# The weight setup of a fused adaLN block: Wv Wo in three fp32r products, its low halves spread over two engines

## The chip, the cores and the metric

One Trainium2 chip, all 8 cores, one batch element (2048 rows of 512) on each; every core computes the shared weights for itself. The metric is the device time in microseconds of the slowest core.

## The reference, cut to what matters

```python
mod = (silu(c) @ wmod).reshape(B, 6, 1, -1)
sa, ca, ga, sb, cb, gb = (mod[:, i] for i in range(6))       # ga, gb: magnitude at least 0.25
h = layernorm(x) * (1 + ca) + sa
q, k, v = h @ Wq + bq, h @ Wk + bk, h @ Wv + bv
# windows of 128 rows every 64 rows; scale 32 ** -0.5
out = average_over_windows(softmax(q_w @ k_w.T * scale) @ v_w)
x = x + ga * (out @ Wo + bo)
h = layernorm(x) * (1 + cb) + sb
x = x + gb * (h @ (W + up_aux @ lora_up @ lora_down @ down_aux).T + b)
```

The attention uses one product over all 512 channels, so the kernel folds the weights: scores need only M = Wq Wk^T, and values and output only Wv Wo.

## The kernel before, in words

A core holds its 16 row tiles of 128x512 in `x_sb`. Every product of activations runs in fp32r, on values split into a high half (ScalarE copies the fp32 value into an fp32r tile, `high`, L612) and a low half (the fp32 value minus the high half, `low`, VectorE L823 or GpSimd L1179); `three` (L319) makes high x high, high x low and low x high. Each engine has its own instruction list, written out by hand, and semaphores tie them.

The setup, in TensorE's order (L377 to L438): a few products that only keep it busy; M from the four row pieces of Wq and Wk (L381); the bias products into banks v and y (L399); then Wv Wo, `value_weights(j)` (L351) for piece j = 0 to 3, each of four 128-row blocks n into the banks o, s, v, y. Pieces 0 and 1 (`SPLIT_VO = 2`) are plain fp32 products straight from the staged weights `vo_raw` (L364); pieces 2 and 3 go through `three` from the halves in `uT` (L367). Between the pieces stand: transposes of the normalised tiles 0 to 3 (`transpose_n1`, L325), transposes of the bias rows into columns (L412), the sum `kap` of the row constants (L424), the lora_down product (L429), and the transposes that make rows of the gate and of z (`row_from`, L344). Then 21 steps s begin (L514) at s = -3: the projection of step s makes part s + 3 of u = M h (`project`, L452); scores, softmax, values, output and feed-forward follow some steps behind.

ScalarE (L672 to L738) makes the high halves of Wq and Wk (`split_qk`), repeats bias columns (L686), splits M (L692), copies the bias rows out (L694, L696), normalises tiles 0 and 1, makes the high halves of pieces 2 and 3 of Wv Wo (L699), and then takes each tile through its affine step (`modulate`: four 128x128 steps on the transposed tile, scale 1 + ca, bias sa, L622) and its high half (L635). VectorE (L960 to L1032) makes low halves of Wq and Wk, the modulation sums (`modulation(kind)`, L898: four 128x512 products with the silu row, each with a sum, once the rows of that kind have landed), the statistics of tiles 0 to 3 and 4 to 7 (`group_variances`, L849), the low halves of M (`low_m`), normalises tiles 2 and 3 (L939), makes the low halves of pieces 2 and 3 of Wv Wo (L945), the bias columns and z (L993 to L1007), the low halves of the tiles (`low_h1`) and the gate (`gates`). GpSimd takes the power -0.5 of the variances (L1210) and, later, the low halves of the feed-forward weights and row additions.

SP issues nearly all DMAs in one order (L258 to L315): Wq and Wk, the CA rows of wmod, x tiles 0 to 3, piece 0 of Wv Wo, the SA rows, pieces 1 to 3, the lora columns, down_aux, GA, x tiles 4 to 7, GB, up_aux, CB, SB, W. Pieces of Wv Wo land where those of Wq and Wk were, so each waits for the low halves of the piece of Wq and Wk that it replaces (L270, L271). The x tiles 8, 10, 12 and 14 share their places with small tensors (`Z_REP`, `LORA_UP`, `GB_ROW`, `UP`, L136) and land last.

In the steps before the first scores (s = -3 to -1) VectorE makes the four CB products and adds one to them; the four SB products stand in step 0 behind the weighting of tile 0's probabilities (L1147).

## Time and profile before

| what | us |
| --- | --- |
| runs shown | 270.51, 270.25, 253.13 |
| their median | 270.25 |
| the profiled execution | 253.27 |
| its span, slowest core (6) | 251.5 |
| spans of the eight cores | 249.3 to 251.5 |

The profile is of one execution and of its slowest core. A span runs from the first to the last instruction; the time of an execution is longer by what lies around it. PE is TensorE, PEld its weight loads, DVE VectorE, ACT ScalarE, POOL GpSimd, SP the queue that issues DMAs. An arrow in brackets names what ended the idle time in front of an instruction.

### The profile page before, as it was taken

Reading aid. Unit: us, or ns where it says so; the run is one execution under the profiler, and the core shown is the slowest. Engines: PE = TensorE matmul, PEld = TensorE weight load, DVE = VectorE, ACT = ScalarE, POOL = GpSimd, SP = SyncE. Lnnn points to the kernel's source line nnn. Section 1 sums busy time; section 2 is a strip of 40 time slices with the busy share of each in tenths; the row PEclk is TensorE's granted clock in tenths of the full one; section 3 lists DMA queues with packets and bytes.
Section 4 is the critical chain, followed back from the end, with each engine's and each line's share of the span. In section 5 each row is a group of like instructions: output and inputs, shape, how many; then the busy total and the mean of one; then the engine's idle time right before and its main releaser. Section 6 shows DMA issues by size and latency. Waiting matters only on the chain.

```text
span 251.5 us, 3829 instructions; the slowest of 8 cores (249.3 to 251.5 us)
## 1 busy us (share of the span) xinstructions
PE 243.2 (97%) x1238; PEld 198.8 (79%) x1238; DVE 194.7 (77%) x508; ACT 153.1 (61%) x402; POOL 77.3 (31%) x83
## 2 busy tenths in 40 slices
PE   7999979999998999999999999999999999999995
PEld 7787548678686888888888888888888888888874
DVE  2289879999899998888869696858476667876765
ACT  5364597899576877475949494934434356355441
POOL 2021000005963973224404040504042231442220
PEclk9999999999999999999999999999999999999999
DMA  6999999920450011000110101010101010110012
GB/s 153 254 320 333 272 333 317 301 68 11 105 148 1 0 42 46 20 23 0 46 42 0 42 3 42 1 44 1 42 0 44 0 42 0 42 46 35 7 44 83
DMA packets 10967, 21.06 MB, mean 84 GB/s; under 512 B 1326, under 2 KB 1838, under 8 KB 10948
## 3 DMA queue, kind: packets, MB, share of 16 engines
q1 hardware_dynamic: 10660, 20.82, 26.4%
q8 instruction: 10, 0.16, 0.3%
q14 instruction: 9, 0.07, 0.1%
q10 hardware_dynamic: 288, 0.01, 0.1%
HBM read 16.63 MB, written 4.19 MB: 83 GB/s over the span
## 4 chain that ended last, share of the span: by engine, by line
PE 65%; DVE 18%; DMA 10%; issue 2%; SPq 2%; ACT 1%; POOL 0%; DVEq 0%; ACTq 0%
DMA mod_rows<-wmodT 7%; PE bank_o L321 5%; PE bank_o L323 5%; PE bank_o L322 5%; PE bank_v L321 5%; PE bank_v L322 5%; PE bank_v L323 5%; DMA x_sb<-wq_wk 4%; DVE mod_rows L902 3%; PE bank_t L511 3%; PE bank_y L321 3%; PE bank_s L323 3%; PE bank_y L323 3%; PE bank_s L321 3%; PE bank_s L322 3%; PE bank_y L322 3%
## 5 line engine op out<-in xcount | busy, mean ns | idle before, releaser
L622 ACT ACTIVATE bank_t<-bank_t,modc 128x128 f32<-128x128 f32 x108 | 39.9, 434 | 0.5 <-PE bank_t L511 0.3
L1250 POOL TENSOR_TENSOR x_sb<-x_sb,r_row 128x512 f32<-128x512 f32 x16 | 20.7, 1294 | 48.4 <-DVE kap L1090 48.3
L806 ACT ACTIVATE soft<-bank_s,neg_max 64x128 f32<-64x128 f32 x64 | 22.7, 357 | 19.3 <-DVE neg_max L1120 19.1
L321 PE MATMUL bank_v<-vo_w,hT 128*128 128x512 f32 x68 | 27.1, 398 | 0.0
L322 PE MATMUL bank_v<-vo_w,hT 128*128 128x512 f32 x68 | 26.6, 391 | 0.0
L323 PE MATMUL bank_v<-vo_w,hT 128*128 128x512 f32 x68 | 26.5, 390 | 0.0
L613 ACT ACTIVATE pT<-bank_s 128x256 fp32r<-128x256 f32 x16 | 6.1, 383 | 32.2 <-PE bank_s L545 32.2
L321 PE MATMUL bank_o<-ff_w,h2T 128*128 128x512 f32 x60 | 23.8, 397 | 0.1
L323 PE MATMUL bank_o<-ff_w,h2T 128*128 128x512 f32 x60 | 23.4, 390 | 0.0
L322 PE MATMUL bank_o<-ff_w,h2T 128*128 128x512 f32 x60 | 23.3, 389 | 0.0
L1255 POOL TENSOR_TENSOR x_sb<-x_sb,r_row 128x512 f32<-128x512 f32 x16 | 20.6, 1290 | 4.4 <-DVE n L1154 4.4
L321 PE MATMUL bank_s<-hT,uT 128*128 128x256 f32 x64 | 18.2, 285 | 0.0
L323 PE MATMUL bank_s<-hT,uT 128*128 128x256 f32 x64 | 18.1, 283 | 0.0
L322 PE MATMUL bank_s<-hT,uT 128*128 128x256 f32 x64 | 18.1, 282 | 0.0
L1184 POOL TENSOR_TENSOR rstd<-ve,minus_half 128x1 f32<-128x1 f32 x8 | 5.0, 620 | 37.8 <-DVE ve L832 37.7
L824 DVE TENSOR_TENSOR uT<-x_sb,uT 128x512 fp32r<-128x512 f32 (+1 forms) x13 | 8.0, 648 | 10.4 <-ACT uT L613 10.4
L1259 POOL TENSOR_TENSOR rstd<-ve,minus_half 128x1 f32<-128x1 f32 x16 | 9.3, 584 | 21.6 <-DVE ve L832 21.6
L323 PEld LDWEIGHTS bank_v<-vo_w,hT 128*128 128x128 f32 x68 | 12.8, 188 | 2.8
L1090 DVE CUSTOM_DVE_ANT_0 junk<-x_sb,z_row,kap 128x512 f32<-128x512 f32 x16 | 14.8, 926 | 0.0
L321 PEld LDWEIGHTS bank_v<-vo_w,hT 128*128 128x128 f32 x68 | 12.8, 188 | 2.4 <-issue 0.2
L322 PEld LDWEIGHTS bank_v<-vo_w,hT 128*128 128x128 f32 x68 | 12.8, 189 | 2.3 <-issue 0.2
L824 DVE TENSOR_TENSOR pT<-bank_s,pT 128x256 fp32r<-128x256 f32 x16 | 6.8, 423 | 9.5 <-ACT pT L613 9.5
(267 smaller groups left out, 697.0 us busy)
## 6 DMA issues: line engine op xcount, KB each, us to landing
x_sb<-x SPq DMA_DIRECT2D x16, 256.0 KB, 8.4
out<-x_sb SPq DMA_DIRECT2D x15, 256.0 KB, 2.0
stage<-wmodT SPq DMA_DIRECT2D x3, 1024.0 KB, 13.2
mod_rows<-wmodT SPq DMA_DIRECT2D x3, 1024.0 KB, 15.1
x_sb<-wv_wo SPq DMA_DIRECT2D x4, 512.0 KB, 14.9
x_sb<-wq_wk SPq DMA_DIRECT2D x2, 512.0 KB, 9.2
stage<-wT SPq DMA_DIRECT2D x1, 1024.0 KB, 12.5
x_sb<-wq_wk SPq DMA_DIRECT2D x3, 256.0 KB, 3.6
```

The costliest lines, as they stand in the source:

```text
L321: pe.matmul(o, left(HI), right(HI), start=start, stop=False)
L322: pe.matmul(o, left(HI), right(LO), start=False, stop=False)
L323: return pe.matmul(o, left(LO), right(HI), start=False, stop=stop)
L511: last = pe.transpose(t2_bank(t, k, copy)[:, chunk(k)], n2[:, chunk(k)], ident[:])
L622: last = act.activation(bank[:, chunk(k)], bank[:, chunk(k)], ACT.Identity, bias=modc[:, bias, k:k + 1], scale=modc[:, scale, k:k + 1])
L806: last = act.activation(dst[rows, keys], scores[rows, keys], ACT.Exp, bias=neg_max[rows, half + w:half + w + 1], accum_out=sums[rows, w:w ...
L824: dve.tensor_tensor(dst, src, high.bitcast(F32), ALU.subtract).then_inc(made, 1)
L902: dve.tensor_tensor_reduce(src[:, k, :], src[:, k, :], silu_row[:], 1.0, 0.0, ALU.mult, ALU.add, modc[:, kind, k:k + 1]).then_inc(mod_made, 1)
L1090: dve.tensor_tensor_reduce(junk[:], x_sb[:, t, :], z_row[:], rstd1[:, t:t + 1], kap_0[:, t:t + 1], ALU.mult, ALU.add, kap[:, t:t + 1]).the ...
L1250: pool.tensor_tensor(xt, xt, r1_row[:], ALU.add).then_inc(r1_added, 1)
L1255: pool.tensor_tensor(xt, xt, r2_row[:], ALU.add).then_inc(r2_added, 1)
L1259: pool.tensor_tensor(rstd2[:], ve2[:], minus_half[:, 0:1], ALU.pow).then_inc(rstd2_made, 1)
```

## The change

- All four pieces of Wv Wo are made by `three`. ScalarE makes the high halves of all of them: piece 0 between the first and the second split of M, piece 1 behind the last, 2 and 3 further on. The low halves of pieces 0, 2 and 3 are GpSimd's, those of piece 1 VectorE's. The halves of pieces 0 and 1 lie in the free columns of `hT` that tiles 4 to 7 take later (`vo_half`).
- SP issues x tiles 0 to 3 ahead of CA, and pieces 0 and 1 of Wv Wo ahead of CA and SA.
- VectorE does the statistics of tiles 0 to 3 and the low halves of M ahead of CA, and no longer normalises tiles 2 and 3 (ScalarE does). It applies the affine step of tile 1, in place of ScalarE.
- The half of piece 2 that makes banks o and s moves ahead of the lora_down product; the lora_up product moves ahead of the transpose of tile 4. Repeats of bias columns on ScalarE move forward, that of bv back.
- The CB products are GpSimd's, in step -2; ScalarE sums them (three in step 0, one in step 1) and adds one. The SB products are split: two in step -2, one in step 0 before tile 0's weights, one behind. The splits of the second and third part of u come a step earlier. Tile 3's low half stands ahead of the second group's statistics.
- x tiles 10 and 14 trade the small tensor that they share a place with.

Cut to its core:

```diff
-SPLIT_VO = 2
+EARLY_VO = 2
+        def vo_half(w, j, which):
+            if j < EARLY_VO:
+                return hT[:, w, 2 * j + which, HALF + GROUP * P:HALF + RING * P]
+            return uT[:, w, which, j, :]
-        Z_REP, LORA_UP, GB_ROW, UP = range(RING, N, 2)
+        Z_REP, UP, GB_ROW, LORA_UP = range(RING, N, 2)
@@ SP
-                load_mod(CA)
                 for t in range(GROUP):
                     load_x(t)
...
-                load_vo(0)
+                for j in range(EARLY_VO):
+                    load_vo(j)
+                load_mod(CA)
                 load_mod(SA)
-                for j in range(1, CH):
+                for j in range(EARLY_VO, CH):
                     load_vo(j)
@@ TensorE
                 def value_weights(j, blocks=(2, 0, 1, 3)):
-                    if j < SPLIT_VO:
-                        pe.wait_ge(in_vo[j], 16)
+                    if j == 1:
+                        pe.wait_ge(vo1_lo, 2)
                     else:
-                        pe.wait_ge(vo_lo, 2 * (j - SPLIT_VO + 1))
+                        pe.wait_ge(vo_lo, 2 * max(j, 1))
...
-                        if j < SPLIT_VO:
-                            last = pe.matmul(vo_banks[n][:], vo_raw[:, j, 0, chunk(n)], vo_raw[:, j, 1, :],
-                                             start=j == 0, stop=False)
-                        else:
-                            last = three(vo_banks[n][:], lambda w: uT[:, w, 0, j, chunk(n)],
-                                         lambda w: uT[:, w, 1, j, :], False, j == CH - 1)
+                        last = three(vo_banks[n][:], lambda w: vo_half(w, j, 0)[:, chunk(n)],
+                                     lambda w: vo_half(w, j, 1), j == 0, j == CH - 1)
...
+                value_weights(2, (2, 0))
                 pe.wait_ge(h1_lo, 1)
...
-                value_weights(2, (2, 0))
+                value_weights(2, (1, 3))
                 transpose_n1(3)
-                value_weights(2, (1, 3))
@@ ScalarE
                 for n in range(CH):
                     act.wait_ge(m_made, n + 1)
                     act.activation(m_w[:, HI, n, :], m_banks[n][:], ACT.Copy, scale=SCALE).then_inc(m_hi, 1)
+                    if n == 0:
+                        high_vo(0)
+                high_vo(1)
                 act.wait_ge(z_made, 1)
                 high(z_parts, bank_v[:], z_taken)
+                normalise1(0)
+                normalise1(1)
                 act.wait_ge(ub_made, 1)
                 high(ub_parts, bank_y[:], ub_taken)
-                normalise1(0)
-                normalise1(1)
-                for j in range(SPLIT_VO, CH):
-                    act.wait_ge(in_vo[j], 16)
-                    for w in range(2):
-                        high(uT[:, HI, w, j, :], vo_raw[:, j, w, :], vo_hi)
-                for t in range(GROUP - 1):
-                    modulate1(t)
+                normalise1(2)
+                normalise1(3)
+                high_vo(2)
+                modulate1(0)
+                high_vo(3)
+                act.wait_ge(h1_made_1, CH)
+                high(hT[:, HI, :, slot(1)], as_cols(t1_bank(1)[:]), h1_hi)
+                modulate1(2)
...
+                def sum_cb(part):
+                    for k in part:
+                        src = mod_home[CB][:, k, :]
+                        act.wait_ge(cb_product, k + 1)
+                        act.activation(src, src, ACT.Copy, accum_out=modc[:, CB, k:k + 1]).then_inc(cb_summed, 1)
@@ VectorE
+                group_variances(0)
+                low_m(0)
+                group_shift(0)
+                for n in range(1, CH):
+                    low_m(n)
+                low_vo_1()
                 dve.wait_ge(silu_taken, 1)
                 modulation(CA)
                 add_one(CA)
-                low_m(0)
-                group_variances(0)
-                for n in range(1, CH):
-                    low_m(n)
-                group_shift(0)
                 modulation(SA)
-                for j in range(SPLIT_VO, CH):
-                    normalise1(j)
-                    low_vo(j)
...
+                dve.wait_ge(t1_made, 2)
+                for k in range(CH):
+                    part = t1_bank(1)[:, chunk(k)]
+                    dve.tensor_scalar(part, part, modc[:, CA, k:k + 1], modc[:, SA, k:k + 1], ALU.mult,
+                                      ALU.add).then_inc(h1_made_1, 1)
                 low_h1(0)
@@ GpSimd
+                    if g == 0:
+                        for j in (0, 2, 3):
+                            for which in range(2):
+                                pool.wait_ge(vo_hi, 2 * j + which + 1)
+                                low(vo_half(LO, j, which), vo_raw[:, j, which, :],
+                                    vo_half(HI, j, which)).then_inc(vo_lo, 1)
...
+                    if s == -2:
+                        pool.wait_ge(in_mod[CB], 16)
+                        pool.wait_ge(silu_taken, 1)
+                        pool.wait_ge(gate_step, 8)
+                        for k in range(CH):
+                            src = mod_home[CB][:, k, :]
+                            pool.tensor_tensor(src, src, silu_row[:], ALU.mult).then_inc(cb_product, 1)
```

## Rows read from the trace of the kernel before

**Rows 1.** The page: its head and part 1, the busiest engines

```profile
span 251.5 us, 3829 instructions; the slowest of 8 cores (249.3 to 251.5 us)
...
PE 243.2 (97%) x1238; PEld 198.8 (79%) x1238; DVE 194.7 (77%) x508; ACT 153.1 (61%) x402; POOL 77.3 (31%) x83
...
```

**Rows 2.** Busy time in stretches: length, PE, PEld, DVE, ACT, POOL, clock, DMA, GB/s

```profile
...
19.50:42.20 22.70, 21.23 (x100) 14.20 (x100) 19.19 (x54) 15.77 (x35) 1.03 (x1) 1.00 1.00 312
...
93.00:240.00 147.00, 147.00 (x776) 124.49 (x775) 111.67 (x286) 85.31 (x248) 44.50 (x45) 1.00 0.07 24
...
```

**Rows 3.** Waits of PE in the whole run: line, releaser, us, times, longest

```profile
...
PE bank_s L545 <- DVE soft L1145: 0.8, 1, 0.8
PE bank_t L341 <- DVE bias_products L996: 0.6, 1, 0.6
...
PE bank_t L429 <- DVE hT L824: 0.5, 1, 0.5
...
```

**Rows 4.** PE in order of time: start, us, line, what, count, idle before

```profile
...
23.16 1.02 PE L364 MATMUL bank_o<-x_sb 128*128 128x512 f32 x2
...
26.60 0.60 PE L341 MATMUL bank_t<-ident,n 128*128 128x128 f32 x4
...
38.74 0.39 PE L321 MATMUL bank_o<-uT 128*128 128x512 f32 x1
...
41.47 0.60 PE L348 MATMUL bank_u<-ident,r_row 128*128 128x128 f32 x4
...
42.26 0.48 PE L321 MATMUL bank_x<-hT,m_w 128*128 128x512 f32 x1
...
```

**Rows 5.** DVE in order of time, before 22 us

```profile
...
16.61 0.69 DVE L902 CUSTOM_DVE_ANT_0 stage<-stage,r_row 128x512 f32<-128x512 f32 x1 [1.01 <-DMA stage<-wmodT]
...
19.86 2.46 DVE L856 BATCH_NORM_STATS2 stats<-x_sb 128x6 f32<-128x512 f32 x4
...
```

**Rows 6.** DVE in order of time, 25 to 68 us

```profile
...
25.16 0.69 DVE L902 CUSTOM_DVE_ANT_0 stage<-stage,r_row 128x512 f32<-128x512 f32 x1 [0.42 <-DMA stage<-wmodT]
...
35.43 0.69 DVE L902 CUSTOM_DVE_ANT_0 mod_rows<-mod_rows,r_row 128x512 f32<-128x512 f32 x1 [1.42 <-DMA mod_rows<-wmodT]
...
38.60 0.17 DVE L915 TENSOR_SCALAR sign_c<-modc 128x4 f32<-128x4 f32 x1
...
66.34 1.40 DVE L1145 SCALAR_TENSOR_TENSOR soft<-soft,weights 128x256 f32<-128x256 f32 x1
67.67 1.77 DVE L902 CUSTOM_DVE_ANT_0 mod_rows<-mod_rows,r_row 128x512 f32<-128x512 f32 x1
...
```

**Rows 7.** The DMA of Wv Wo piece 1: its issue and its landing

```profile
...
L272 SPq DMA_DIRECT2D x_sb<-wv_wo x1: 2321/2321/2321, 10.8 to 10.8; - x1
...
DMA to landing us min/median/max: 15.6/15.6/15.6
...
```

**Rows 8.** ACT in order of time, 17 to 64 us

```profile
...
17.70 0.60 ACT L692 ACTIVATE m_w<-bank_s 128x512 fp32r<-128x512 f32 x1 [2.31 <-PE bank_s L323]
...
28.73 1.15 ACT L613 ACTIVATE uT<-x_sb 128x512 fp32r<-128x512 f32 x2 [2.44 <-DMA x_sb<-wv_wo]
...
31.19 1.46 ACT L622 ACTIVATE bank_t<-bank_t,modc 128x128 f32<-128x128 f32 x4
...
44.77 1.52 ACT L650 ACTIVATE n<-x_sb,shift,rstd 128x512 f32<-128x512 f32 x2 [1.58 <-DVE shift L883]
...
63.85 0.36 ACT L806 ACTIVATE soft<-bank_s,neg_max 64x128 f32<-64x128 f32 x1 [0.55 <-DVE neg_max L1120]
...
```

**Rows 9.** POOL in order of time, from 65 us

```profile
...
64.88 4.01 POOL L1188 TENSOR_TENSOR stage<-stage,x_sb 128x512 f32<-128x512 f32 x3
...
```

**Rows 10.** DVE in order of time, the affine step of tile 15

```profile
...
245.05 0.74 DVE L1166 TENSOR_SCALAR bank_t<-bank_t,modc 128x128 f32<-128x128 f32 x2 [1.19 <-PE bank_t L511]
...
```

**Rows 11.** PE in order of time: the first two transposes of probabilities

```profile
...
69.39 0.38 PE L545 MATMUL bank_s<-ident,soft 128*128 128x128 f32 x2
...
81.67 0.44 PE L545 MATMUL bank_s<-ident,soft 128*128 128x128 f32 x2 [0.83 <-DVE soft L1145]
...
```

More of the change, by code:

```diff
@@ L397, in _ @@
                         last.then_inc(silu_row_made, 1)
-                pe.wait_ge(rep_lo, len(reps))
-                for cols, which, o, made in ((bk_cols, 0, bank_v, z_made), (bq_cols, 1, bank_y, ub_made)):
+                for n in range(len(reps)):
+                    pe.wait_ge(rep_lo, n + 1)
                     for j in range(CH):
-                        for w in (HI, LO):
-                            last = pe.matmul(o[:], cols[:, j, :], uT[:, w, which, j, :], start=j == 0 and w == HI,
-                                             stop=j == CH - 1 and w == LO)
-                    last.then_inc(made, 1)
+                        bias_products_of(j, n)
                 value_weights(0)
@@ L670, in split_qk, with high_vo @@
                         high(uT[:, HI, 0, j, :], qk_raw[:, j, 0, :], qk_hi)
+                def high_vo(j):
+                    act.wait_ge(in_vo[j], 16)
+                    for which in range(2):
+                        high(vo_half(HI, j, which), vo_raw[:, j, which, :], vo_hi)
                 act.dma_start(c_col[:], c_cols).then_inc(in_c, 16)
@@ L679, in _ @@
                 act.activation(e_col[:], c_col[:], ACT.Exp, scale=-1.0).then_inc(e_made, 1)
+                act.wait_ge(in_bias, 16)
+                for hi, _, which in reps:
+                    repeat(hi, bias_c[:, which, :]).then_inc(rep_hi, 1)
                 split_qk(1)
@@ L684, in _ @@
                 split_qk(3)
-                act.wait_ge(in_bias, 16)
-                for hi, _, which in reps:
-                    repeat(hi, bias_c[:, which, :]).then_inc(rep_hi, 1)
                 act.wait_ge(silu_row_made, 1)
@@ L744, in _ @@
                     t = s + U
-                    if has(t) and t not in (1, GROUP - 1):
+                    if has(t) and t not in (1, 2, GROUP - 1):
                         high_u(t)
@@ L810, in _ @@
                     if s == 0:
+                        sum_cb(range(0, 3))
                         act.wait_ge(bvo_made, 1)
@@ L816, in _ @@
                         normalise1(RING + s)
+                    if s == 1:
+                        sum_cb(range(3, CH))
+                        act.wait_ge(cb_summed, CH)
+                        act.wait_ge(ones_made, 1)
+                        act.activation(modc[:, CB, :], modc[:, CB, :], ACT.Identity, bias=ones[:, 0:1]).then_inc(cb_set, 1)
                     t = s + T1
@@ L852, in group_variances @@
                     for n, t in enumerate(tiles):
[L853 removed]
+                        if g == 1 and n == 0:
                             low_h1(GROUP - 1)
@@ L937, in low_qk, with low_vo_1 @@
                         low(uT[:, LO, 0, j, :], qk_raw[:, j, 0, :], uT[:, HI, 0, j, :], wq_lo)
-                def normalise1(t):
-                    dve.wait_ge(group_rstd, 1)
-                    dve.wait_ge(t1_made, 2)
-                    dve.tensor_scalar(n1[:, t % 2, :], x_sb[:, t, :], mv1[:, t, 0:1], rstd1[:, t:t + 1], ALU.subtract,
-                                      ALU.mult).then_inc(n1_made, 1)
-                def low_vo(j):
-                    for w in range(2):
-                        dve.wait_ge(vo_hi, 2 * (j - SPLIT_VO) + w + 1)
-                        low(uT[:, LO, w, j, :], vo_raw[:, j, w, :], uT[:, HI, w, j, :], vo_lo)
+                def low_vo_1():
+                    for which in range(2):
+                        dve.wait_ge(vo_hi, 2 + which + 1)
+                        low(vo_half(LO, 1, which), vo_raw[:, 1, which, :], vo_half(HI, 1, which), vo1_lo)
                 def low_h1(t):
@@ L1122, in _ @@
                     t = s + T1
+                    if s == 0:
+                        modulation(SB, range(2, 3))
                     if has(t) and s >= 0:
@@ L1147, in _ @@
                     if s == 0:
-                        modulation(SB)
+                        modulation(SB, range(3, CH))
                     t = s - 1
```

64 lines of the change are left out of this document (35 added, 29 removed).

## The prediction

> **What bounds the kernel now.** First the page's head and its busy times: TensorE is busy for 243.2 of the 251.5 us of the span, so the time can only fall where TensorE works less or waits less [rows 1]. Then the stretches: from 93 to 240 us TensorE is busy for all of 147.0 us, so nothing done there to the other engines is worth anything, and a gain won before it is a plain shift of what follows; in the setup stretch, 19.5 to 42.2 us, it is busy for 21.23 of 22.70 us [rows 2]. Then the waits of TensorE: 0.6 us for VectorE's bias columns, 0.5 us for tile 0's low half, and later 0.8 us for the softmax of tile 1 [rows 3]. TensorE's order of time gives the checkpoints: Wv Wo starts at 23.16 us and the first projection at 42.26 us [rows 4]. The granted clock is 1.00 in both stretches [rows 2], so no term is added for it. The median of the runs shown, 270.25 us, is 17 us above the profiled execution (253.27 us), which lies beside their lowest (253.13 us); my sum is made against 253.27 us, of which 1.8 us lie outside the span, and is meant for executions like that one. The measurement can tell about 2% of this kernel, 5 us.
>
> **The products of Wv Wo.** Removed: 8 plain fp32 products. Those of piece 0 run from 23.16 to 26.60 us, 0.86 us each [rows 4]; piece 1 is alike. Added: 24 fp32r products. Twelve such products, those of piece 3, take the 2.73 us from 38.74 us to the transpose at 41.47 us, 0.228 us each [rows 4]. So 6.88 us become 5.47 us: **minus 1.4 us**, all on TensorE's own queue. As the products are of the form that pieces 2 and 3 have already, I give this term little doubt (1.2 to 1.6).
>
> **When their operands are there.** Landings: the CA rows at 16.6 us [rows 5], SA at 25.2 us [rows 6], Wv Wo piece 1 at 10.8 + 15.6 = 26.4 us [rows 7]. CA took 4.7 us after the last Wq Wk piece; x, then piece 0, then SA and piece 1 followed. The new order is x, pieces 0 and 1, CA, SA, the same bytes by 26.4 us. I take x at 16 us, piece 0 at 17.5, piece 1 at 19, CA at 22.5 and SA at 26.4. Bounds for piece 1: 16.6 us (where CA landed) and 26.4 us (as now). Piece 1 is issued at 10.8 us in either order, since it waits for VectorE's low halves, and CA and SA queue behind that wait on SP; the queue still holds x then, so I cost that at nothing.
>
> ScalarE: the first split of M starts at 17.70 us [rows 8]; then come the two high halves of piece 0, 1.15 us as the row at 28.73 us has them, the other three splits (to 21.5 us), piece 1 (22.7), the z row (23.3), two normalisations (1.52, 24.8) and the ub row (25.4). TensorE wants that last one at 23.16 + 3 x 0.69 = 25.2 us: a new wait of 0.2 us. The four highs and two more normalisations, 3.8 us, lie in ScalarE's present idle time; 2.44 us of it stand in front of 28.73 us alone [rows 8].
>
> GpSimd: each low half is a 128x512 subtraction; three such operations take 4.01 us, 1.34 each [rows 9]. The statistics (2.46 us, now begun at 19.86 us behind CA [rows 5]) can end at 18.6 us, the power follows to 19.7, and two low halves are ready at 22.4 us, ahead of 23.16 us: no wait. Piece 2 arrives as now: highs from 28.73 to 29.9 us, low halves on GpSimd at 30.7 and 32.0 us. VectorE did those in 0.65 us each, so here the slower engine shows: TensorE arrives at 31.3 us (23.16 + 0.2 + 5.5 for pieces 0 and 1 + 2.4 for transposes, columns and kap), and waits until 32.1: **plus 0.8 us** (0 to 1.5). Piece 3 is ready at 35.1 us, wanted at 36.4 us.
>
> **What the waits of now become.** The 0.6 us for the bias columns [rows 3] go: VectorE reaches them after SA, 26.4 + 2.5 = 28.9 us, and TensorE comes for them after 30.6 us. The 0.5 us for tile 0 go too, as the half piece moved ahead of them fills the time. Another 0.4 us of the 1.47 us idle go with tile 1, whose affine step runs on VectorE: two chunks take 0.74 us [rows 10], four 1.4 us, where ScalarE spends 1.46 us on them in the chain that starts at 31.19 us [rows 8]. **Minus 1.5 us.** Next late is the GA gate: its rows land at 35.43 us whatever the order, four products and the gate steps take until 38.5 us where they now end after 38.60 us [rows 6], ScalarE repeats the column by 39.5 us, and TensorE wants it at 39.2 us: **plus 0.2 us**, with 0.2 us for the ub row. Sum at the first projection: -1.4 - 1.5 + 0.8 + 0.4 = -1.7, and 0.2 us of a plain-to-fp32r changeover go with the lora product's new place: -1.9 us, 40.4 instead of 42.26 us.
>
> **After the first projection.** The low half of tile 3 now stands ahead of the second group's statistics, so the power and shift come about 0.6 us earlier, and normalisation of tile 4 starts at 44.2 instead of 44.77 us [rows 8]. TensorE does the lora product first and loses at most 0.1 us. ScalarE is the tight engine from there to the first exponentials at 63.85 us [rows 8]: it keeps its instructions, so these come only 0.6 to 0.9 us earlier, while TensorE is 1.8 us early. The cover is in the first softmax: its last step ends at 67.74 us [rows 6] and TensorE takes it at 69.39 us [rows 11], 1.65 us later; after the change some 0.5 us remain. CB: four products of 0.61 us and the added one leave VectorE; GpSimd does four products (5.4 us at 1.34) before it is asked for lora_up, and ScalarE sums them in four passes. A pass I bound from below by a 128x512 copy, 0.6 us (a split of M [rows 8]), and from above by 1.1 us, a copy with the 0.36 us row at 63.85 us once more [rows 8]; I take 0.8, 2.4 us behind the first exponentials, where ScalarE waits for TensorE today; if not hidden, they delay the split of tile 0's probabilities by up to 1 us. SB: two products move to before the first scores, one to the gap before tile 0's weights, and one stays behind them, where VectorE now spends 3.5 us from 67.67 us on all four [rows 6]. So VectorE is early for tile 1 by what TensorE is, and the 0.83 us wait at 81.67 us [rows 11] stays about as it is. Later steps and the tail are unchanged.
>
> **Where GpSimd and VectorE meet.** The product at 67.67 us took 1.77 us against 0.69 us for the same form at 35.43 us [rows 6]; GpSimd was in its run of three, 64.88 to 68.89 us [rows 9]. So a VectorE operation that comes upon a GpSimd operation can lose up to 1.1 us. The change adds ten GpSimd operations: six low halves, of which two meet the low halves of M, two meet the z steps at 29.4 us and two the affine step; and four CB products, which meet the two early SB products. I count half a block at the z steps (covered by the wait for piece 2) and one for SB (covered above): 0 now, up to 1.5 us at worst.
> The Trainium skill, SBUF — State Buffer, section Who interferes with whom, says that a VectorE instruction with two SBUF inputs and a GpSimd one that reads SBUF shut each other out for the whole instruction, while one with a single SBUF input outside the two-port modes is free. By that rule z_ca and SB's products lose up to a whole GpSimd operation each and the PSUM-fed steps nothing, so the sum would end at the second case below; by the rows alone the losses are covered.
>
> **The cases.** Forecast: 253.3 - 1.8 = 251.5 us, span 249.7 us.
> (a) Eaten: the blocks come on top. Two at the z steps put kap at 32.5 us and tile 1 a microsecond late, one more sits before tile 3's low half: 1.4 us of the 1.8 are lost, 252.9 us. For it: the lengthened product [rows 6, 9]. Against: most of VectorE's operands there are PSUM.
> (b) More: VectorE, freed of three products and their blocks, ends tile 1's softmax early and the 0.8 us wait goes, as does half of the wait for piece 2: 250.4 us.
> (c) Slower: Wv Wo lands late, and ScalarE, in order, carries the delay. From the landing of piece 1, 1.15 us of highs, 0.6 z, 1.5 normalisations and 0.6 ub must pass before the fourth product of piece 0. No delay up to 25.2 - 3.85 = 21.4 us; slower than before from 24 us. At 26.4 us, as now, ub is ready at 30.3 us, 5.1 us late; less the 0.8 us wait that this hides and the 1.9 us gain, 255.7 us. Against: a megabyte less lies ahead of it.
> (d) The shift is lost to the GA gate or to ScalarE before the first scores, and only the place of the wait changes: 253.3 us.
>
> Chances: forecast 0.45, (a) 0.22, (b) 0.18, (c) 0.08, (d) 0.07. The range 249.8 to 253.8 us holds all but (c) and the far ends. Faster by over 2% (under 248.2 us) needs every wait of the setup to go and more, 0.04; slower by over 2% (over 258.3 us) only a late landing with a further wait, 0.02; the same 0.94.
>
> **What would show it.** TensorE: 12 products for piece 0 in 2.8 us from 23.2 us; a wait before piece 2 on GpSimd's low half that ends near 32.1 us; the first projection at 40.4 us; the first scores 1.7 us early; the stretch from 93 us on as full as now. ScalarE: piece 0's highs right behind the first split of M. It is wrong if the first projection starts after 41.5 us, if piece 1 lands after 21.4 us, if VectorE's SB or z steps take over 1 us, or if the exponentials of tile 0 come later than 63.3 us.

## The result, and the profile after

| what | us |
| --- | --- |
| kernel before, six executions | 252.76, 253.13, 253.15, 270.25, 270.51, 270.90 |
| changed kernel, six executions | 268.04, 268.27, 268.37, 268.41, 268.57, 269.72 |
| ratio given with them | 1.0595, 95% interval 1.0552 to 1.0639 |
| the changed kernel again, twelve executions on one chip (e2 below) | 251.30 to 252.65 in seven, 268.16 to 268.98 in five |
| ratio given with them to the kernel before on that chip, from executions without such cores | 0.9958, interval 0.9933 to 0.9983 |

The first ratio says 6% slower, and it can't be understood without one thing: it sets executions of the changed kernel in which two or more cores ran at a lower granted clock against executions of the kernel before in which none did. Like with like (last row) the changed kernel is 0.4% faster. The view of the cores of the changed kernel's profiled execution shows what the median over a die hides:

```profile
core 0: 249.7 us, clock 1.000
core 1: 249.0 us, clock 1.000
core 2: 266.1 us, clock 0.887
core 3: 266.0 us, clock 0.886
core 4: 249.4 us, clock 1.000
core 5: 248.9 us, clock 1.000
core 6: 265.9 us, clock 0.886
core 7: 266.2 us, clock 0.886
die 0 (median of its cores): 257.8 us, clock 0.943
die 1 (median of its cores): 257.7 us, clock 0.943
```

One program, two groups of cores: four end at 249 to 250 us, as those of the kernel before do [rows 1], and two pairs of neighbours, 2 and 3, 6 and 7, end 16 us later. Both dies have one such pair, so the dies look alike. The stretches of core 2 (length, busy time and instructions of PE, PEld, DVE, ACT, POOL, then the granted clock, the DMA share and GB/s):

```profile
10.00:12.00 2.00, 1.79 (x8) 1.52 (x9) 0.58 (x2) 1.15 (x2) 0.00 (x0) 0.97 0.94 231
12.00:24.00 12.00, 12.00 (x49) 9.99 (x48) 10.37 (x28) 7.40 (x14) 3.54 (x3) 0.81 0.99 331
...
60.00:150.00 90.00, 90.00 (x408) 75.33 (x407) 69.07 (x178) 60.06 (x168) 41.10 (x39) 0.81 0.13 33
150.00:170.00 20.00, 20.00 (x91) 16.92 (x90) 12.97 (x32) 9.34 (x25) 4.06 (x5) 0.81 0.07 27
172.00:210.00 38.00, 38.00 (x200) 32.29 (x199) 26.03 (x65) 19.19 (x57) 11.56 (x11) 1.00 0.06 22
```

And of core 0 in the same execution:

```profile
12.00:24.00 12.00, 12.00 (x56) 9.91 (x55) 10.63 (x28) 8.10 (x15) 3.54 (x3) 1.00 0.95 306
...
60.00:150.00 90.00, 89.17 (x458) 73.70 (x457) 78.25 (x200) 66.08 (x184) 43.81 (x42) 1.00 0.12 36
...
93.00:240.00 147.00, 147.00 (x778) 124.67 (x777) 111.33 (x286) 85.17 (x248) 44.53 (x45) 1.00 0.07 26
```

The clock of core 2 falls to 0.81 at 12 us, while M is made, which the change leaves as it is on TensorE, and is back at 171 us with TensorE as busy as before. In 90 us core 2 runs 408 TensorE instructions where core 0 runs 458. At that pace core 2 does in 159 us what takes core 0 142 us (159 x 408 / 458): that is where the 16 us come from. The pace falls by less than the clock: between 104 and 108 us one 128x512 fp32r product follows another after 0.262 us on core 2, and between 99 and 102 us after 0.227 us on core 0, a ratio of 1.15 where the clocks have 1.23; no run tells why. From 93 us on the undisturbed core 0 has TensorE full, as in [rows 2].

So the change itself is read from an undisturbed core. TensorE of core 0 in order of time, after:

```profile
23.63 0.39 PE L329 MATMUL bank_o<-hT 128*128 128x512 f32 x1
...
26.36 0.60 PE L349 MATMUL bank_t<-ident,n 128*128 128x128 f32 x4
...
32.14 0.35 PE L434 MATMUL bank_u<-kap_parts,ones 128*128 128x2 f32 x2 [0.51 <-DVE kap_parts L1031]
32.36 0.48 PE L329 MATMUL bank_o<-uT 128*128 128x512 f32 x1
...
39.65 0.63 PE L356 MATMUL bank_u<-ident,r_row 128*128 128x128 f32 x4
...
40.47 0.48 PE L329 MATMUL bank_x<-hT,m_w 128*128 128x512 f32 x1
...
68.13 0.44 PE L555 MATMUL bank_s<-ident,soft 128*128 128x128 f32 x2 [0.25 <-DVE soft L1172]
...
81.25 0.50 PE L329 MATMUL bank_y<-v_sb,pT 128*128 128x512 f32 x1 [0.59 <-DVE pT L856]
```

Twelve products of piece 0 take the 2.73 us from 23.63 to 26.36 us, where the four plain ones took 3.44 us [rows 4]. Four waits are new. The sum kap waits for z. The transpose that makes the gate's row, at 39.65 us, comes 0.45 us after the last product of piece 3 (39.20 us), where the kernel before has 0.23 us: the repeated column that it takes is ready at 39.50 us (ScalarE, 38.88 + 0.62). The transpose of tile 0's probabilities waits for the softmax, and tile 1's output product for the split of its probabilities. Behind the first and the third, VectorE of core 0:

```profile
19.80 1.24 DVE L915 SCALAR_TENSOR_TENSOR shift<-mv,rstd 128x4 f32<-128x4 f32 x1 [0.31 <-POOL rstd L1238]
...
30.11 0.57 DVE L1025 TENSOR_TENSOR z_ca<-bias_products,modc 128x4 f32<-128x4 f32 x1 [0.31 <-DVE bias_products L1020]
30.61 1.31 DVE L1028 CUSTOM_DVE_ANT_0 bias_prod<-bias_products,modc,bias_sum 128x4 f32<-128x4 f32 x1
...
31.92 1.36 DVE L1035 TENSOR_SCALAR bank_x<-bank_x,modc 128x128 f32<-128x128 f32 x4
...
55.06 0.73 DVE L934 CUSTOM_DVE_ANT_0 mod_rows<-mod_rows,r_row 128x512 f32<-128x512 f32 x1
...
55.72 1.77 DVE L934 CUSTOM_DVE_ANT_0 mod_rows<-mod_rows,r_row 128x512 f32<-128x512 f32 x1
...
62.41 1.67 DVE L934 CUSTOM_DVE_ANT_0 mod_rows<-mod_rows,r_row 128x512 f32<-128x512 f32 x1
...
65.56 1.08 DVE L1170 TENSOR_SCALAR soft<-soft,weights 128x256 f32<-128x256 f32 x1
```

and GpSimd of core 0:

```profile
19.73 2.54 POOL L1208 TENSOR_TENSOR hT<-x_sb,hT 128x512 fp32r<-128x512 f32 x2
29.20 2.70 POOL L1208 TENSOR_TENSOR uT<-x_sb,uT 128x512 fp32r<-128x512 f32 x2 [6.92 <-ACT uT L623]
...
51.43 5.52 POOL L1253 TENSOR_TENSOR stage<-stage,r_row 128x512 f32<-128x512 f32 x4 [7.67 <-DVE gate_c L952]
...
62.27 1.26 POOL L1208 TENSOR_TENSOR h2T<-x_sb,h2T 32x512 fp32r<-32x512 f32 x1
63.61 4.19 POOL L1216 TENSOR_TENSOR stage<-stage,x_sb 128x512 f32<-128x512 f32 x3
```

Each lengthened VectorE row begins inside a GpSimd row: steps on four numbers per partition take 0.57 to 1.31 us beside the low halves, and SB products take 1.77 us beside the CB products and 1.67 us beside the rows at 62 us. Not each such row is lengthened: the SB product at 55.06 us, also beside the CB products, took 0.73 us. The affine step at 31.92 us works from PSUM and is not lengthened.

The third wait is such a case too. The first step of tile 0's weighting, with one input of 128x256 from SBUF, took 1.08 us at 65.56 us; in the kernel before it took 0.41 us (core 6), though GpSimd's run of three lay over it there as well [rows 9]:

```profile
65.90 0.41 DVE L1143 TENSOR_SCALAR soft<-soft,weights 128x256 f32<-128x256 f32 x1
```

So a row beside GpSimd can be lengthened and need not be; what decides it here, no run tells. With the SB product that now stands ahead of it at 62.41 us, this step makes VectorE so late that TensorE stands idle for 0.25 us at 68.13 us. Behind the fourth wait, ScalarE of core 0:

```profile
78.81 0.62 ACT L761 ACTIVATE stage<-stage 128x512 f32<-128x512 f32 x1
79.33 0.19 ACT L761 ACTIVATION_READ_ACCUMULATOR stage<-stage 128x1 f32 x1
79.55 0.30 ACT L848 ACTIVATE modc<-modc,ones 128x4 f32<-128x4 f32 x1
79.76 0.71 ACT L652 ACTIVATE hT<-hT 128x256 fp32r<-128x256 f32 x2
80.37 0.36 ACT L623 ACTIVATE pT<-bank_s 128x256 fp32r<-128x256 f32 x1
```

The fourth CB sum and the added one stand ahead of the split of tile 1's probabilities (pT) that TensorE is waiting for.

Where the time of the change goes, as the mean over the eight cores of one execution of each kernel on one chip, all undisturbed, start on TensorE in us (e1 and e2 below):

```
                              before   after   difference
transpose of tile 0           26.41    25.79   -0.6
transpose of tile 2           31.89    30.48   -1.4
kap                           32.34    31.67   -0.7
first projection              40.99    40.00   -1.0
first scores                  59.16    58.36   -0.8
probabilities of tile 0       68.05    67.67   -0.4
probabilities of tile 1       80.32    78.62   -1.7
probabilities of tile 2       91.89    90.98   -0.9
last transpose                242.57   241.67  -0.9
```

The products give 1.4 us by the transpose of tile 2. The wait at kap takes 0.7 back and 0.3 is won after it. Up to the first scores 0.2 is lost, and 0.4 more at tile 0's softmax; the wait for tile 1's softmax is gone, which gives 1.3; the fourth CB sum takes 0.8.

### The profile page after: what moved, and what is told of

Read it like the earlier page. It is cut to its first block, busy times and chain, and to the rows that moved or that the text cites. A ratio compares the mean times of both kernels' runs of the same rounds, so it can differ in the third digit from the quotient of the medians.

```text
span 266.2 us, 3861 instructions; the slowest of 8 cores (248.9 to 266.2 us)
## 1 busy us (share of the span) xinstructions
PE 261.4 (98%) x1246; PEld 218.9 (82%) x1246; DVE 194.0 (73%) x499; ACT 156.9 (59%) x413; POOL 89.3 (34%) x93
## 4 chain that ended last, share of the span: by engine, by line
PE 97%; DVE 1%; issue 0%; POOL 0%; DVEq 0%; POOLq 0%
PE bank_v L330 7%; PE bank_v L329 7%; PE bank_v L331 7%; PE bank_o L329 6%; PE bank_o L331 6%; PE bank_o L330 6%; PE bank_s L329 4%; PE bank_s L331 4%; PE bank_s L330 4%; PE bank_u L331 4%; PE bank_u L329 4%; PE bank_u L330 4%; PE bank_x L329 3%; PE bank_x L331 3%; PE bank_x L330 3%; PE bank_y L329 3%
## 5 line engine op out<-in xcount | busy, mean ns | idle before, releaser
L329 PE MATMUL bank_v<-vo_w,hT 128*128 128x512 f32 x68 | 28.7, 422 | 0.0
L330 PE MATMUL bank_v<-vo_w,hT 128*128 128x512 f32 x68 | 28.2, 414 | 0.0
L331 PE MATMUL bank_v<-vo_w,hT 128*128 128x512 f32 x68 | 28.1, 413 | 0.0
L329 PE MATMUL bank_o<-ff_w,h2T 128*128 128x512 f32 x60 | 24.9, 414 | 0.1
L331 PE MATMUL bank_o<-ff_w,h2T 128*128 128x512 f32 x60 | 24.5, 408 | 0.0
L330 PE MATMUL bank_o<-ff_w,h2T 128*128 128x512 f32 x60 | 24.4, 406 | 0.0
L856 DVE TENSOR_TENSOR pT<-bank_s,pT 128x256 fp32r<-128x256 f32 x16 | 6.8, 424 | 18.1 <-ACT pT L623 18.1
L329 PE MATMUL bank_s<-hT,uT 128*128 128x256 f32 x64 | 19.0, 298 | 0.0
L331 PE MATMUL bank_s<-hT,uT 128*128 128x256 f32 x64 | 18.9, 295 | 0.0
L330 PE MATMUL bank_s<-hT,uT 128*128 128x256 f32 x64 | 18.8, 294 | 0.0
L660 ACT ACTIVATE n<-x_sb,shift,rstd 128x512 f32<-128x512 f32 x16 | 12.7, 811 | 6.4 <-PE bank_t L349 3.1
L331 PEld LDWEIGHTS bank_v<-vo_w,hT 128*128 128x128 f32 x68 | 13.9, 204 | 2.9
L329 PEld LDWEIGHTS bank_v<-vo_w,hT 128*128 128x128 f32 x68 | 14.0, 205 | 2.6 <-issue 0.3
L330 PEld LDWEIGHTS bank_v<-vo_w,hT 128*128 128x128 f32 x68 | 13.9, 204 | 2.5 <-issue 0.3
L1070 DVE TENSOR_TENSOR x_sb<-x_sb,bank_o 128x512 f32<-128x512 f32 x15 | 10.3, 686 | 6.5 <-PE bank_o L331 6.5
```

The costliest lines, as they stand in the source:

```text
L329: pe.matmul(o, left(HI), right(HI), start=start, stop=False)
L330: pe.matmul(o, left(HI), right(LO), start=False, stop=False)
L331: return pe.matmul(o, left(LO), right(HI), start=False, stop=stop)
L660: act.activation(dst, x_sb[:, t, :], ACT.Identity, bias=shift1[:, t:t + 1], scale=rstd1[:, t:t + 1]).then_inc(n1_made, 1)
L856: dve.tensor_tensor(dst, src, high.bitcast(F32), ALU.subtract).then_inc(made, 1)
L1070: dve.tensor_tensor(xt, xt, o[:, cols], ALU.add).then_inc(out_made, 1)
```

## The experiments

"Fallen" below is a core whose granted clock stays near 0.81 for a long stretch, and pairs are the cores 0 and 1, 2 and 3, 4 and 5, 6 and 7. Spans are means over the cores that have not fallen, averaged over executions, with the standard error in brackets. Three theories were held against each other: the fall strikes either kernel (A), the change brings it (B), fewer warming products hinder it (C).

**e1, the kernel before, and e2, the changed kernel, as they are, on one chip.** No edit.

> The kernel before once more, for the clock of each core in many executions. Theory A (the fall of the clock near 12 us strikes pairs of neighbouring cores by chance, in either kernel alike): executions near 253 us with all cores at clock 1.0 and executions near 270 us with one to three pairs at 0.886, in about the same shares as for the changed kernel. Theory B (the change itself brings the fall): most executions of this kernel near 253 us, those of the changed kernel all near 268 us.

> The changed kernel once more. Theory A: cores at clock 1.0 span 249.0 to 249.8 us, cores at 0.886 span 266 us, and some executions, near 251.2 us, have no pair that fell. Theory B: every execution has at least one pair that fell, near 268.4 us.

Measured: e1 had a fallen pair in 8 of 13 executions (10 of 52 pairs), undisturbed spans 250.20 (0.04); e2 in 5 of 12 (8 of 48 pairs), undisturbed spans 249.40 (0.10), ratio 0.9958 (0.9933 to 0.9983). Executions without a fallen pair: medians 253.05 and 252.01. With one: 270.38 and 268.58. B falls: the change does not bring the fall, and is 0.8 us faster in spans and 1.0 us in time where nothing falls.

**e3, the repeats of the bias columns back where they were** on ScalarE.

```diff
-                act.wait_ge(in_bias, 16)
-                for hi, _, which in reps:
-                    repeat(hi, bias_c[:, which, :]).then_inc(rep_hi, 1)
                 split_qk(1)
...
                 split_qk(3)
+                act.wait_ge(in_bias, 16)
+                for hi, _, which in reps:
+                    repeat(hi, bias_c[:, which, :]).then_inc(rep_hi, 1)
```

> The changed kernel with the bias column copies on ScalarE, and so GpSimd's two low halves, back behind the last split of Wq and Wk, as in the kernel before: the only instructions of the compute engines that the change moves into the time before the clock falls. Theory B in its first form (these bring the fall): executions near 251 to 252 us with all cores at 1.0 become as frequent as for the kernel before. Theory A: the same share of fallen pairs as in the changed kernel, and cores at 1.0 unchanged within 0.3 us.

Measured: 7 of 52 pairs fallen, undisturbed spans 249.45, ratio 0.9981 (0.9951 to 1.0011). The place of these repeats has nothing to do with the fall, and is worth nothing measurable.

**e4, six warming products in place of 13; e5, the same in the kernel before; e6, nine.**

```diff
-WARM = 13
+WARM = 6
```

> The changed kernel with 6 instead of 13 of the products that only keep TensorE busy ahead of M, so that it stands idle for some 3 us before its first real product. If the fall hangs on what TensorE has done in its first 12 us, whatever brought it (theory C), then fewer or no pairs fall and executions near 251 to 253 us appear in most rounds; the first products of M may run at the lower level and cost 0 to 3 us. By theories A and B in their plain form the share of fallen pairs stays that of the changed kernel.

> The kernel before with 6 instead of 13 of the products that keep TensorE busy ahead of M. Theory A with C (the fall strikes either kernel alike, and hangs on TensorE's first 12 us): no pair falls in some 12 executions, where 36 of 192 pairs of the unchanged kernel before fell; undisturbed cores span 250.3 + 0.4 = 250.7 us, and the time is 253.3 us in every execution. If C is wrong and the 0 of 48 was luck or belongs to the changed kernel alone: about 9 of 48 pairs fall and about half of the executions are near 270 us.

> The changed kernel with 9 of those products instead of 13. Theory C: fewer pairs fall than the 18 of 72 of the changed kernel with 13; undisturbed cores span 249.4 to 249.8 us, between those with 13 and with 6. If the number of these products does not matter: some 10 of 48 pairs fall.

Measured: e4 none of 48 pairs, median 252.40, ratio 0.9980 (0.9958 to 1.0003), undisturbed spans 249.81, so 0.4 us are paid for it. That looked like C. e5 and e6 ran on a second chip, where the kernel before had 28 of 44 pairs fallen: e5 13 of 28, e6 5 of 24. e5, the stretches of core 6:

```profile
12.00:30.00 18.00, 18.00 (x91) 13.50 (x90) 14.77 (x45) 9.33 (x17) 2.39 (x3) 1.00 1.00 315
36.00:60.00 24.00, 24.00 (x103) 19.36 (x102) 21.55 (x60) 19.04 (x39) 2.30 (x2) 0.81 0.69 211
60.00:180.00 120.00, 120.00 (x543) 101.22 (x543) 90.59 (x232) 74.25 (x204) 46.64 (x45) 0.81 0.10 29
```

The fall comes at 34 us here, not at 12, and with six warming products too, in the kernel before as well. C holds, at most, for falls that come at 12 us. The 5 of 24 pairs of e6 can't be told from the 22 of 64 of e7 and e8, which have 13 warming products and ran on the same chip. e6 had two executions without a fallen pair (253.07 and 254.83); the ratio of 0.9327 (0.9222 to 0.9431) that came with it is the first artefact with its sign turned, and is not read.

**e7, the fourth CB sum forward; e8, piece 2's low halves back on VectorE**. In e7 the sum and the added one stand behind the split of tile 0's probabilities and no longer ahead of that of tile 1's; in e8 the low halves stand behind the z steps. Both ran on the second chip.

```diff
@@ e7, ScalarE, step 1
                         high(pT[:, HI, :], probT, pt_hi)
+                    if s == 1:
+                        sum_cb(range(3, CH))
...
-                    if s == 1:
-                        sum_cb(range(3, CH))
@@ e8, VectorE and GpSimd
+                low_vo_1(2)
...
-                        for j in (0, 2, 3):
+                        for j in (0, 3):
```

> The changed kernel with ScalarE's fourth CB sum and the added one moved behind the high half of tile 0's probabilities, where ScalarE waits 1.7 us for TensorE, away from the place ahead of the high half of tile 1's probabilities. Theory: these three instructions (0.98 us) make TensorE wait 0.6 us before tile 1's output product; the wait goes and the undisturbed span falls from 249.4 to 248.8 us. Rival: VectorE is as late for that low half anyway, so the span stays within 0.2 us of 249.4.

> The changed kernel with the two low halves of Wv Wo piece 2 on VectorE, behind the z steps, instead of on GpSimd. Theory: the z product and z_ca took up to 1.3 us each only because GpSimd's low halves ran beside them; they fall to about 0.2 us each, TensorE's wait before the kap product (0.3 to 0.9 us) goes, and the undisturbed span falls by 0.2 to 0.6 us. Rival: the operations are slow by themselves, or VectorE's added 1.2 us make tile 1 and with it the first projection as late as before: no change or up to 0.5 us more.

Measured: undisturbed spans 249.36 (0.13) and 249.89 (0.06), where the kernel before has 251.27 there; 11 of 32 pairs fallen in each. The changed kernel itself didn't run on that chip, so the spans of 248.8 us and of 0.2 to 0.6 us less that were expected can't be judged, and the gain over it is read from the trace; against the kernel before, e7 gains 1.9 us and e8 1.4 us in spans, and the changed kernel 0.8 to 1.0 us on the first and third chip. e7, ScalarE of core 7:

```profile
78.36 0.71 ACT L652 ACTIVATE hT<-hT 128x256 fp32r<-128x256 f32 x2
79.10 0.39 ACT L623 ACTIVATE pT<-bank_s 128x256 fp32r<-128x256 f32 x1
```

and its TensorE:

```profile
80.02 0.50 PE L329 MATMUL bank_y<-v_sb,pT 128*128 128x512 f32 x1
```

The wait of 0.59 us is gone, and from the probabilities of tile 1 to those of tile 2 it takes 11.58 us (mean of the undisturbed cores) where the changed kernel takes 12.36: the sum in the wrong place costs 0.8 us. e8: the wait of kap is gone, and another stands in its place, for the low halves of piece 2; later VectorE stands idle for 0.29 us before it weights tile 1's probabilities, which neither the changed kernel nor e7 has. TensorE and VectorE of core 2:

```profile
31.92 0.50 PE L329 MATMUL bank_o<-uT 128*128 128x512 f32 x1 [0.75 <-DVE uT L856]
...
78.28 0.35 DVE L1171 TENSOR_SCALAR soft<-soft,weights 128x256 f32<-128x256 f32 x1 [0.29 <-DVE weights L1167]
```

In the mean of the undisturbed cores kap comes 0.52 us after the transpose of tile 2, not 1.19 as in e2, but the first projection comes 9.46 us after it, where e2 has 9.52. From the probabilities of tile 0 to those of tile 1 it takes 11.21 us in place of 10.95, and the wait for the split after that is 0.3 us shorter. So the trace of e8 shows a wait that moved, and hardly a gain.

**e9 to e12, on a third chip**, where all 23 executions of the kernel before had a fallen pair (68 of 92): e9 the changed kernel, e10 with plain products for pieces 0 and 1 again, e11 with the edits of e7 and e8 together, e12 that with `WARM = 6`. The edit of e10, in `value_weights` (as the raw pieces are read longer, the load of up_aux and the repeat of z wait for these products too):

```diff
-                        last = three(vo_banks[n][:], lambda w: vo_half(w, j, 0)[:, chunk(n)],
-                                     lambda w: vo_half(w, j, 1), j == 0, j == CH - 1)
+                        if j < EARLY_VO:
+                            last = pe.matmul(vo_banks[n][:], vo_raw[:, j, 0, chunk(n)], vo_raw[:, j, 1, :],
+                                             start=j == 0, stop=False)
+                        else:
+                            last = three(vo_banks[n][:], lambda w: vo_half(w, j, 0)[:, chunk(n)],
+                                         lambda w: vo_half(w, j, 1), False, j == CH - 1)
```

> The changed kernel a third time, beside many executions of the kernel before on the same chip. Theory A: like with like, it is 0.9 to 1.0 us less in undisturbed cores' spans, and 1.9 to 2.4 us less in the spans of cores that fell; the share of pairs that fall is that of the kernel before within chance (or lower), so that the medians over all executions do not put it at 1.06 of the kernel before. Theory B: its share of fallen pairs is clearly above.

> The changed kernel with pieces 0 and 1 of Wv Wo multiplied as plain fp32 products again, while all halves are still made and waited for. Theory: TensorE's transpose of tile 2 starts 1.4 us later, of which the wait before kap (0.3 to 0.9 us) hides a part, so undisturbed cores span 0.8 to 1.2 us more than the changed kernel, and cores that fell 1.5 us more. Rival (the gain is the new order, not the products): 0 to 0.3 us.

> The changed kernel with both edits: the fourth CB sum moved behind tile 0's probabilities, and the low halves of piece 2 on VectorE. Theory: their gains add, 0.6 and 0.4 us below the changed kernel in undisturbed cores' spans, 1.0 us together. Rival: the two waits follow each other on the same chain and the sum is that of one, 0.6 us.

> The same with 6 instead of 13 of the products ahead of M. Theory C (the fall hangs on TensorE's first 12 us): fewer pairs fall than in the same kernel with 13, on this chip too, at 0.2 to 0.5 us more in undisturbed cores' spans. If the earlier 0 of 48 was that chip's alone: as many fall.

Measured, undisturbed spans: before 250.54 (0.07), e9 249.53 (0.18), e10 249.91 (0.13), e11 248.65 (0.13), e12 248.87 (0.07). Pairs fallen: e9 15 of 32, e10 35 of 56, e11 15 of 32, e12 20 of 48. e9 gives the gain of the change again, 1.0 us; the fallen cores missed what was expected, at 268.16 us against 268.61, 0.5 us and not 1.9 to 2.4. e10 missed: the transpose of tile 2 came 1.5 us later than in e9 (32.12 against 30.66), as the products' term says, but the first projection only 0.5 us later and the end 0.4 us (0.2), between what was expected and what the rival gives. Its fallen cores, without twelve at a mean clock under 0.85 in three executions of 279 to 283 us, span 268.21 us, as in e9 and not 1.5 us more. The three-product form is worth 1.4 us on TensorE's queue, and a microsecond of it is then spent waiting for kap and piece 2. e11: VectorE of core 0,

```profile
28.91 0.16 DVE L1025 TENSOR_TENSOR z_ca<-bias_products,modc 128x4 f32<-128x4 f32 x1 [0.31 <-DVE bias_products L1020]
29.06 0.22 DVE L1028 CUSTOM_DVE_ANT_0 bias_prod<-bias_products,modc,bias_sum 128x4 f32<-128x4 f32 x1
...
29.28 1.28 DVE L856 TENSOR_TENSOR uT<-x_sb,uT 128x512 fp32r<-128x512 f32 x2
30.48 1.37 DVE L1036 TENSOR_SCALAR bank_x<-bank_x,modc 128x128 f32<-128x128 f32 x4
```

the z steps take 0.16 and 0.22 us again with no GpSimd row over them, while the affine step, from PSUM, takes what it took. Both edits together gain 0.9 us (0.2) over e9. That the second edit has a part in it isn't shown: e7's trace alone accounts for 0.8 us, the error can't tell the 1.0 us that was expected from the rival's 0.6, and in e11's trace too a wait of 0.4 to 0.6 us for piece 2's low halves has taken the place of kap's on four of six undisturbed cores. e12 shows 20 of 48 pairs fallen with six warming products: C does not hold on this chip. Against the kernel before, executions with a fallen pair on both sides, e10 has a ratio of 0.9984 (0.9963 to 1.0005) and e12 0.9981 (0.9962 to 1.0001); for e11 no ratio is on record.

**e13, the changed kernel, and e14, both edits, once more**, on a fourth chip. No new edit.

> The changed kernel as it is, a fourth time, beside the kernel before on the same chip. Theory A (the pair's clock falls by chance, in both kernels, and the change itself is worth 0.9 to 1.1 us): executions without a fallen pair end 0.8 to 1.2 us under those of the kernel before, a ratio of 0.996, and the undisturbed cores' spans differ by 0.8 to 1.1 us. Theory B (the change brings the fall): all or nearly all executions of this kernel have a fallen pair where some of the kernel before have none.

> Piece 2's low halves back on VectorE and ScalarE's fourth CB sum behind the split of tile 1's probabilities, both together, beside the changed kernel and the kernel before on the same chip. Theory A: undisturbed cores' spans 1.7 to 2.1 us under the kernel before and 0.8 to 1.0 us under the changed kernel, executions without a fallen pair 250.6 to 251.3 us, ratio 0.991 to 0.994. The rival (the two fixes lengthen the first stretch and only the sampling of the earlier chip favoured them): not under the changed kernel by more than 0.3 us.

Measured: on that chip every execution of every kernel had fallen cores (before 22 of 44 pairs, e13 24 of 44, e14 16 of 32; always cores 0 to 3), so what was asked of executions without one can't be answered, and no ratio with an interval was given. Undisturbed spans: before 250.89 (0.05), e13 250.44 (0.09), e14 249.86 (0.08); median times 269.94, 268.87 and 268.53. The order is that of the third chip; the gains in spans, 0.45 and 1.0 us, are half of what was expected, and here cores 4 to 7 too lose clock from 20 to 34 us. The rival, that the two edits gain no more than 0.3 us over the changed kernel, falls: they gain 0.6 us (0.1) here and 0.9 us in e11. It is also less than the 0.8 us that the CB sum alone costs in e7's trace, so the second edit's part stays open. The clock of core 0 in e13 goes up and down:

```profile
14.00:50.00 36.00, 35.74 (x158) 28.60 (x159) 31.50 (x90) 24.94 (x51) 9.60 (x8) 0.82 0.98 311
50.00:60.00 10.00, 10.00 (x51) 8.34 (x50) 9.53 (x22) 9.09 (x19) 5.10 (x5) 0.98 0.21 74
68.00:86.00 18.00, 18.00 (x82) 15.27 (x81) 15.04 (x36) 13.47 (x35) 11.09 (x11) 0.81 0.23 74
```

The version with both edits beats both kernels in the undisturbed spans of two chips; an interval for that from executions without a fallen pair is open.

## Why the prediction was wrong

**The step that failed** is the sentence that the granted clock is 1.00 in both stretches, "so no term is added for it", and the next one, which set the median of 270.25 us aside. The stretches were those of one core in one execution, an undisturbed one. Two of the three times shown were 17 us above it; that called for a case of its own: executions in which a pair of cores has the lower clock, about 268 us after the change, with a chance of at least the kernel before's. A case for them was missing, so the forecast of 251.5 us and its range missed 268.39 us, the median of the six. The six executions of the changed kernel all had one. With a fallen pair in 5 of 12 executions, as in e2, six of six would come up once in some 190 times; on the third chip it was 7 of 8, on the fourth 11 of 11. Which chip the first six ran on isn't known, so why all six had one stays open; the counts of pairs on four chips (table at the end) don't bear out that the change is to blame.

**Without the fall**, the forecast of 251.5 us stands against 252.01 us, median of the seven executions of e2 without a fallen pair, between the forecast and the 252.9 us of case (a); its span of 249.7 us stands against 250.2 us, median of their slowest cores. The gain forecast was 1.8 us; 0.9 to 1.0 came on two chips and 0.45 on the fourth. That the forecast lies so near is in part luck, as misses of both signs below cancel. By the prediction's own terms:

- The products, minus 1.4 us: right. The transpose of tile 2 came 1.4 us earlier (e2), and 1.5 us later when it was undone (e10).
- The landings: piece 0 at 8.1 + 10.0 = 18.1 us against 17.5, piece 1 at 11.1 + 8.6 = 19.7 us against 19. VectorE never waited for CA, and for SA until 26.98 us, against 26.4. The case of a late landing did not come about, nor did the wait of 0.2 us for the ub row, in core 0. The one for the GA gate did: 0.2 us in all eight cores of e2 (0.44 us from the product to the transpose, and 0.23 to 0.29 in e1).
- The waits that go, minus 1.5 us: mis-sized. From kap to the first projection the changed kernel needs 8.33 us and the kernel before 8.65, so 0.3 us net of the gate's wait, some 0.5 us in all. They were read from core 6, the slowest, whose first projection starts at 42.26 us [rows 4]; the mean of the kernel before's cores is 41.24 us in that same execution. Core 5, whose first projection starts at 40.01 us, waits for neither the bias columns nor tile 0. A wait that only some cores have is worth its mean over the cores, not its size on the slowest.
- The wait for piece 2, plus 0.8 us: the size fits (0.7 us in the mean, 0.3 to 1.0 us by core in e2), the place does not. TensorE waited at kap, and not for piece 2, since the z steps beside GpSimd's low halves took 1.9 us in place of 0.4. The prediction counted half a block there and took it as covered by the wait for piece 2; yet kap stands ahead of piece 2, and its wait was the one that TensorE met. In e8 and e11, with short z steps, a wait for piece 2 came back on seven of twelve cores, so one wait lies behind the other. The sign given for being wrong, SB or z steps of over 1 us, came: 1.31, 1.77 and 1.67 us. The rule cited in the prediction, from the Trainium skill, SBUF — State Buffer, section Who interferes with whom, agrees with the trace in both halves: operations with two SBUF inputs were lengthened (though not all, see 55.06 us), the one from PSUM was not. The case that this rule points to is (a), at 252.9 us; the "second case" of the prediction's text has to be read so.
- "The cover is in the first softmax": it was used up. The SB product in the gap took 1.67 us and the first step of the weighting 1.08 us beside GpSimd, where 0.69 and 0.41 us stand in the trace of before; in place of 0.5 us of cover TensorE waited 0.25 us, and 0.4 us of the gain went between the first scores and the probabilities of tile 0. The block for SB was called covered; it was not.
- "The 0.83 us wait stays": it went, as in case (b) (the probabilities of tile 1 came 1.7 us earlier), and another took its place just behind, 0.59 us on the halves of the probabilities. The price of a CB sum, 0.8 us, was right (0.62 + 0.19); it was weighed against tile 0's split alone, and the one in step 1 not at all. e7 takes that wait away.
- The exponentials of tile 0 began at 62.59 us (core 0), earlier than the 63.3 us given as the limit, but that limit was taken from the slowest core: in the means of e1 and e2 they come 0.4 us earlier, where 0.6 to 0.9 was forecast. Tile 4's normalisation began at 43.99 against 44.2 us.

## What to carry to other kernels

Ahead of any sum, look at the clock and span of every core and at every time shown: when they fall into two groups, give each group a case and compare within groups, core by core, and never by a median over a die. Take waits that go from the mean over cores, not from the slowest one. Where small VectorE steps stand on the path to TensorE's next product, price them as if beside GpSimd's long operations, and look at what TensorE would wait for next before moving those away. Put a new ScalarE step behind the split that TensorE is about to ask for.

## What the runs showed of the hardware

On three chips neighbouring cores lose clock together, a pair at a time, for about 160 us (12 to 171 us; in other executions from 34 to 194 or from 48 to 208 us), and get it back under the same load. When several pairs fell in a profiled execution, of one die or of both, they fell and came back within 4 us of each other (e3: cores 2 to 5; e10: 4 to 7; e12: 0, 1, 6 and 7). Seven executions, of the kernel before and of variants, took 279 to 283 us, with pairs at a mean clock of 0.81 to 0.85, so low for most of the span. On the fourth chip it was cores 0 to 3 in every execution, up and down in stretches of 4 to 44 us, two neighbours alike, and in one execution cores 4 to 7 as well. The granted clock in it is 0.81, between the levels of 1.2 and 2.4 GHz, and TensorE then runs 408 instructions where an undisturbed core runs 458. The share of pairs goes from 19% to 74% over the chips for one kernel; beside it on the same chip, the changed kernel and its variants never have a clearly larger one:

| chip | kernel before, pairs fallen | changed kernel and its variants |
| --- | --- | --- |
| first (e1 to e4) | 36 of 192 | 15 of 100 (e2, e3); 0 of 48 with six warming products |
| second (e5 to e8) | 28 of 44; 13 of 28 with six | 27 of 88 |
| third (e9 to e12) | 68 of 92 | 85 of 168 |
| fourth (e13, e14) | 22 of 44 | 40 of 76 |

The Trainium skill, TensorE: Matmul & The Clock Gate, section Part 1: The HAM clock gate (the "warmup" mystery), tells of a peak-current limiter that takes a whole die to 13/16 of 2.4 GHz, 1.95 GHz, as long as the load lasts. 13/16 is 0.8125, and the row's 0.81 agrees; but the rows show pairs and not dies on three chips, an end at 171 us under unbroken load, and executions in which no core falls. The measurement decides here. What chooses the pair and the moment, no run tells.

Undisturbed cores are not all alike either. Core 0 of e9 had TensorE busy for 0.79 and 0.96 us of the two stretches of 2 us from 8 to 12 us, and a granted clock of 0.50, the level of 1.2 GHz, from 12 to 14 us; its Wv Wo began at 24.99 us, that of the five other undisturbed cores at 22.3 to 24.0 us.
